# A recurrence over 64 steps: steps 32 to 63 read a 64x64 state instead of all earlier rows

## Chip, cores and metric

One NeuronCore of a Trainium2 chip runs the whole program. The metric is the time of one execution on the device in microseconds; the kernel before was run three times, and one further execution was profiled.

## What is computed

The input is 64 signals of 20000 samples. Each is cut into 158 overlapping frames and transformed (MDCT), which gives `h` of shape 64 x 158 x 128. Here the 64 signals are the time steps of a recurrent layer, and the frames its batch. The two fast-weight scans in the middle matter here:

```python
qkvb = (normed @ W_slow.T).reshape(slen, bsz, H, 5 * D + 2)      # slen 64, bsz 158, H 8, D 64
q, k, rk = softmax(q), softmax(k), softmax(rk)                     # over the last axis
def fw_step(W, inp):                   # first scan: z
    qt, kt, vt, bt = inp
    v_old = einsum('bhij,bhj->bhi', W, kt)
    W = W + (bt * (vt - v_old))[..., :, None] * kt[..., None, :]
    return W, einsum('bhij,bhj->bhi', W, qt)
def rec_step(carry, inp):              # second scan: h
    R, h = carry
    zt, kt, vt, bt = inp               # z, rk, rv, rbeta
    qh = softmax(h)
    v_old = einsum('bhij,bhj->bhi', R, kt)
    R = R + (bt * (vt - v_old))[..., :, None] * kt[..., None, :]
    h = zt + einsum('bhij,bhj->bhi', R, qh)
    return (R, h), h
```

Behind it come an output projection with a residual, a layer norm, and a feed-forward layer with 8 routed experts (two are chosen) and 2 shared ones. All is float32. With u for `bt * (vt - v_old)`, which does not depend on h, step t of the second scan is h(t) = z(t) + the sum over s up to t of u(s) times (rk(s) . softmax(h(t-1))).

## The kernel before

A **chain** is one frame and one head; 160 frames (two of them padding) x 8 heads are 1280 chains. The **tile stage** (`tiles_and_recurrence`) has 80 tiles of two frames. Time and frame lie on the 128 partitions, and a tile makes z, rk and u for its 16 chains with triangular systems on TensorE, in PSUM banks that ACT copies to SBUF. Three banks form a ring; `RING_USES` numbers their uses in a tile, `ring_taker` names the read that a use has to wait for, `take_ring` waits. rk, u and z of a tile are stored to DRAM (`store_rk` L454, and L486, L490) in pieces of 256 bytes.

The **recurrence** (class `Recurrence`) takes chains on the partitions: a pair is 2 groups (g = 0, 1) of 16 frames x 8 heads = 128 chains, so there are 5 pairs. Each group has its own buffers K (rk), U, Z of 64 rows of 64, and `prod`. Step t of a group has four parts:

- KEY (`key_products` L193): `prod<-K,expo`, rows 0 to t of K times e = exp(h(t-1) - max). By DVE for t below 8, by POOL from step 8 on.
- SCORE (`key_scores` L212): DVE sums each row, `scores<-prod`.
- VALUE (`value_products` L199): `prod<-U,scores`, rows of U times their score, written transposed with a stride of t + 2. From step 8 on ACT makes the first (t+1)//6 of these rows (L258), POOL the rest. `z_row` L260 adds the column z(t) x sum(e). `inverse` L218 is 1/sum(e).
- STATE (`state` L226, L230): DVE sums the t + 2 columns, `sums<-prod`, and takes the maximum. On ACT `next_state` makes the shift (L270), the exp with its sum (L273), and h(t) into Z (L277).

`PARTS` lists them in the order t, kind, g, and all engines follow it in order. `part_weight` gives each part a weight; `position` turns a place in a tile into a sum of weights, so the weights set which parts an engine issues between which of its tile operations (`recur` in the bodies of DVE, ACT and POOL). Tiles 0 to 15 run with no recurrence beside them. Tiles 16 to 79 have pairs 0 to 3 beside them, 16 tiles to a pair: steps 0 to 7 (`HEAD_STEPS`) beside the pair's first tile, the rest by weight over 15 tiles. Pair 4 runs beside the first 16 (`BESIDE`) of the 40 batches of `feed_forward`, where ACT's gelu (L1450) shares the engine with it.

SP issues every DMA, in order. In a tile's body it loads the frames of the tile after next, stores rk, res, u and z, and then stores the h rows of the steps done beside this tile (`store_h` L184, after a wait for the last of them). Between pairs `load_pair` L495 waits for all stores of rk, u, z and loads first the 8 head steps, then the other 56.

Of the kernel before, what the change touches and what calls it, by code (L numbers as in the profile page):

```python
# [29 lines left out]
POOL_STEPS = S - POOL_FIRST  # L30
# [6 lines left out]
TURN0, ROUND, KEYS, LAST, TEMP, NORMED, READOUT, RING_USES = 0, 4, 16, 19, 23, 25, 26, 27  # L37
OWN_USES = RING_USES - 4
# [8 lines left out]
def part_weight(kind, t):  # L47
    return (1.0, 1.0, 1.0, 6.0)[kind] + (t + 1) * ((0.35, 1.0, 0.35, 1.0)[kind] if t >= 8 else 1.0) * 0.6
# [50 lines left out]
def by_pool(t):  # L99

    return t >= POOL_FIRST


def act_rows(t):

    return (t + 1) // 6 if by_pool(t) else 0


class Recurrence:
# [4 lines left out]
    def __init__(self, nc, ctx, rk_d, u_d, z_d, h_d):  # L114
        self.rk_d, self.u_d, self.z_d, self.h_d = rk_d, u_d, z_d, h_d
# [10 lines left out]
        self.K = [sb(f"K{g}", [P, S, D]) for g in range(2)]  # L126
        self.U = [sb(f"U{g}", [P, S, D]) for g in range(2)]
        self.Z = [sb(f"Z{g}", [P, S, D]) for g in range(2)]
        self.prod = [sb(f"prod{g}", [P, S + 1, D]) for g in range(2)]
        self.expo = [sb(f"expo{g}", [P, D]) for g in range(2)]  # L130
        self.scores = [sb(f"scores{g}", [P, S]) for g in range(2)]
# [7 lines left out]
        self.h_out = sem("h_out")  # L139
# [17 lines left out]
    def value_rows(self, g, t, a, b):  # L157

        n = t + 2
        return self.prod[g][:].rearrange("p s d -> p (s d)")[:, 0:n * D].rearrange("p (d s) -> p s d", s=n)[:, a:b, :]  # L160

    def load(self, sp, x):

        if not (isinstance(x, int) and x == 0):
# [3 lines left out]
            sp.wait_ge(self.h_out, 32 * PT * x)  # L168
            sp.sem_inc(self.held, 1)
        self.load_steps(sp, x, 0)  # L170
        if not (isinstance(x, int) and x == PAIRS - 1):
            self.load_steps(sp, x, 1)

    def load_steps(self, sp, x, c):
        t, n = ((0, HEAD_STEPS), (HEAD_STEPS, S - HEAD_STEPS))[c]
        for g in range(2):
            for sbuf, dram in ((self.K, self.rk_d), (self.U, self.u_d), (self.Z, self.z_d)):
                sp.dma_start(sbuf[g][:, t:t + n, :].rearrange("p t d -> p (t d)"),
                             self.chains(dram, x, g, t, n)).then_inc(self.loaded[c], 16)

    def store_h(self, sp, x, before, done):

        for g in range(2):
            sp.wait_ge(self.h_ok[g], S * x + done)  # L184
# [48 lines left out]
    def on_dve(self, dve, x, parts):  # L233
        for kind, t, g in parts:
            if kind == KEY:
                if t in (0, HEAD_STEPS):
                    dve.wait_ge(self.loaded[t // HEAD_STEPS], 96 * (x + 1))
                if t == 0:
                    self.start(dve, x, g)
# [1444 lines left out]
```

## Time and profile before

| | us |
|---|---|
| median of 3 runs | 8328.26 (8320.73 to 8330.7) |
| the profiled execution | 8330.32 |
| its span, first to last instruction | 8328.5 |
| end of tile 15, where the first pair's recurrence begins beside the next | 788.7 |
| last h of pairs 0, 1, 2, 3, 4 | 2039.8, 3295.8, 4552.3, 5798.6, 7269.0 |

PE is the TensorE matmul queue, PEld its weight loads, POOL GpSimd, DVE VectorE, ACT ScalarE, SP the queue that issues DMAs. A row names a line, an engine, an operation and its tiles as out<-in. "Busy" is the time in which at least one instruction of the kind was under way; instructions of one engine may overlap by a little, so that many short ones are busy for less than their count times their mean.

### The profile page before, as it was taken

To read this page: it belongs to the slowest core of one execution; us is meant where nothing else is said; L and a number is where in the kernel's file an instruction comes from. 1 tells how busy PE (TensorE), PEld (TensorE's weight loads), DVE (VectorE), ACT (ScalarE), POOL (GpSimd) and SP (SyncE) were. 2 spreads that over 40 slices of the span, in tenths; PEclk is the share of its full clock that TensorE was granted. 3 is DMA by queue.
4 is the path that set the end of the run, shared out by engine and by line. 5 is a ranking of instruction groups with operands and counts; after the bars stand their busy time and mean duration, and the time that the engine had idled before them with its cause. 6 is when DMAs were issued, how large, how long until landed. Compare 5 with 4: busy or idle time off the path is not lost. (4 is left out here: it accounts for less than half of the span.)

```text
span 8328.5 us, 247014 instructions
## 1 busy us (share of the span) xinstructions
PE 5874.8 (71%) x100720; PEld 5072.0 (61%) x100720; DVE 4962.5 (60%) x8175; ACT 4421.4 (53%) x11994; POOL 5326.8 (64%) x1564
## 2 busy tenths in 40 slices
PE   8998766656766666666666666665566666699999
PEld 7777655555655555555555555554455555588888
DVE  3233767766667666667666667665566777722222
ACT  4444655544555444555544555544776665544444
POOL 1000789987789987689987689987467877600000
PEclk9999888778888777888877788777777777799999
DMA  1112100002100002100001100001100000000000
GB/s 29 25 23 82 22 16 19 17 15 77 24 16 18 18 15 64 36 16 18 18 15 50 45 21 18 15 17 49 72 12 15 10 15 10 12 17 18 19 16 13
DMA packets 417695, 213.50 MB, mean 26 GB/s; under 512 B 346762, under 2 KB 406164, under 8 KB 412436
## 3 DMA queue, kind: packets, MB, share of 16 engines
q1 hardware_dynamic: 416660, 198.56, 9.8%
q8 instruction: 789, 12.93, 0.7%
q14 instruction: 246, 2.02, 0.1%
HBM read 104.18 MB, written 94.31 MB: 24 GB/s over the span
## 5 line engine op out<-in xcount | busy, mean ns | idle before, releaser
L193 POOL TENSOR_TENSOR prod<-K,expo 128x576 f32<-128x576 f32 (+43 forms) x560 | 2866.1, 5135 | 604.3 <-ACT expo L273 602.5
L199 POOL TENSOR_TENSOR prod<-U,scores 128x512 f32<-128x512 f32 (+40 forms) x560 | 2128.6, 3865 | 125.5 <-DVE scores L212 125.5
L212 DVE TENSOR_REDUCE scores<-prod 128x1 f32<-128x64 f32 (+46 forms) x640 | 1478.6, 2317 | 1022.3 <-POOL prod L193 1021.9
L226 DVE TENSOR_REDUCE sums<-prod 128x64 f32<-128x128 f32 (+46 forms) x640 | 1523.7, 2381 | 481.1 <-POOL prod L199 266.5
L1396 PE MATMUL ffn_up<-ffn_x2T,ffn_w 128*128 128x256 f32 x3200 | 893.6, 421 | 379.7 <-ACT ffn_hid L1450 379.6
L623 PE MATMUL xps<-X,PQ 64*64 64x64 f32 x20480 | 930.5, 238 | 295.2 <-ACT PQ L977 266.6
L623 PEld LDWEIGHTS xps<-X,PQ 64*64 64x64 f32 x20480 | 819.7, 152 | 399.6 <-issue 399.0
L650 PE MATMUL ring<-PQ 64*64 64x64 f32 x20480 | 924.0, 232 | 193.5 <-ACT kqT L962 182.3
L1450 ACT ACTIVATE ffn_hid<-ffn_up,ffn_b 128x256 f32<-128x256 f32 x1600 | 692.8, 473 | 658.4 <-PE ffn_up L1396 649.6
L258 ACT ACTIVATE prod<-U,scores 128x64 f32<-128x64 f32 x3170 | 853.0, 403 | 329.6 <-DVE scores L212 328.8
L1407 PEld LDWEIGHTS ffn_dn<-ffn_w,ffn_hid 128*128 128x128 f32 x6400 | 906.2, 220 | 104.5 <-ACT ffn_hid L1450 50.6
L1407 PE MATMUL ffn_dn<-ffn_w,ffn_hid 128*128 128x128 f32 x6400 | 910.8, 303 | 63.2 <-ACT ffn_hid L1450 46.6
L646 PE MATMUL ring<-PQ 64*64 64x64 f32 x15360 | 665.2, 225 | 404.9 <-ACT PQ L973 393.7
L650 PEld LDWEIGHTS ring<-PQ 64*64 64x64 f32 x20480 | 812.5, 148 | 202.5 <-issue 202.4
L1396 PEld LDWEIGHTS ffn_up<-ffn_x2T,ffn_w 128*128 128x128 f32 x3200 | 594.8, 207 | 542.8 <-ACT ffn_hid L1450 474.8
L1107 POOL TENSOR_TENSOR soft<-expd,rowinv 128x512 f32<-128x512 f32 x240 | 247.4, 1047 | 918.3 <-DVE rowinv L821 917.8
L646 PEld LDWEIGHTS ring<-PQ 64*64 64x64 f32 x15360 | 573.1, 139 | 423.3 <-issue 421.9
L270 ACT ACTIVATE shift<-minus_max,einv 128x1 f32<-128x1 f32 x630 | 184.9, 294 | 1048.9 <-DVE minus_max L230 1047.9
L973 ACT COPY PQ<-ring 128x512 f32<-128x512 f32 x960 | 548.1, 585 | 280.5 <-PE ring L650 280.3
L1471 POOL TENSOR_TENSOR ffn_rstd<-ffn_vareps,ffn_minus_half 128x2 f32<-128x2 f32 x40 | 27.7, 692 | 1023.9 <-DVE ffn_vareps L1501 1023.0
L984 ACT COPY X<-xps 128x512 f32<-128x512 f32 x960 | 559.5, 585 | 177.0 <-PE xps L623 171.6
L1525 DVE SCALAR_TENSOR_TENSOR ffn_acc<-ffn_dn,ffn_cw,ffn_acc 128x128 f32<-128x128 f32 x800 | 242.2, 343 | 688.1 <-PE ffn_dn L1407 687.6
(116 smaller groups left out, 8420.1 us busy)
## 6 DMA issues: line engine op xcount, KB each, us to landing
rk_scratch<-soft SPq DMA_DIRECT2D x160, 128.0 KB, 2.6
u_scratch<-X SPq DMA_DIRECT2D x160, 128.0 KB, 2.7
z_scratch<-zrow SPq DMA_DIRECT2D x160, 128.0 KB, 2.8
ffn_hs<-h_scratch SPq DMA_DIRECT2D x160, 128.0 KB, 2.8
K<-rk_scratch SPq DMA_DIRECT2D x10, 1792.0 KB, 19.4
U<-u_scratch SPq DMA_DIRECT2D x10, 1792.0 KB, 23.5
Z<-z_scratch SPq DMA_DIRECT2D x10, 1792.0 KB, 27.0
frames<-in_frames SPq DMA_DIRECT2D x80, 96.0 KB, 2.8
```

The costliest lines, as they stand in the source:

```text
L193: eng.tensor_tensor(self.prod[g][:, 0:n, :], self.K[g][:, 0:n, :], self.expo[g][:].unsqueeze(1).to_broadcast([P, n, D]), ALU.mult).then_in ...
L199: eng.tensor_tensor(self.value_rows(g, t, m, n), self.U[g][:, m:n, :], self.scores[g][:, m:n].unsqueeze(2).to_broadcast([P, n - m, D]), AL ...
L212: dve.tensor_reduce(self.scores[g][:, 0:n], self.prod[g][:, 0:n, :], AX_X, ALU.add).then_inc(self.score_ok[g], 1)
L226: dve.tensor_reduce(self.sums[g][:, t % 2, :], self.value_rows(g, t, 0, n + 1).rearrange("p s d -> p d s"), AX_X, ALU.add).then_inc(self.s ...
L258: act.activation(self.value_rows(g, t, row, row + 1).rearrange("p s d -> p (s d)"), self.U[g][:, row, :], ACT.Identity, scale=self.scores[ ...
L623: return pe.matmul(xps[u // 2][w, h, :], Q[u][w, n, :], rhs, start=False, stop=last, skip_group_check=True)
L646: pe.matmul(bank[w, n * S:(n + 1) * S], Q[u][w, n, :], PW[u][w, n, :], start=True, stop=True)
L650: sq = pe.matmul(bank[w, (4 + n) * S:(5 + n) * S], PW[u][w, n, :], Q[u][w, n, :], start=True, stop=True)
L984: act.copy(X[s][:], xps[s][:]).then_inc(x_ok, 1)
L1396: pe.matmul(up[slot][:, 0:T], w1[:, e, f * P:(f + 1) * P], x2T[par][:], start=True, stop=True)\
L1407: last = pe.matmul(dn[e % 2][:, k * IN:(k + 1) * IN], hid[e % 2][:, f, k * P:(k + 1) * P], w2[:, e, f, :], start=(f == 0), stop=(f == FC - 1))
L1450: act.activation(hid[e % 2][:, f, :], up[n % 3][:, 0:T], ACT.Gelu, bias=b1[:, n:n + 1])\
```

## The change

From step 32 on, a step no longer reads all earlier rows of K and U. The sum of the outer products of rk and u over the first 32, 40, 48 and 56 steps (`LEVELS`) is a 64x64 state per chain. TensorE makes all four in the tile stage (`make_levels`), ACT copies them (`copy_level`), SP stores them to a new DRAM tensor of 4 x 160 x 8 x 64 x 64 (`store_levels`). A step t of 32 or more takes the state of its octave of steps, multiplied by e (60 rows by POOL, 4 by ACT), and treats only the 1 to 8 steps since then, its tail, as before (keys by POOL, scores by DVE, value rows by ACT). DVE's sum then runs over 64 + tail + 1 columns. `KEY` now holds POOL's and ACT's state products; POOL has no VALUE part there.

K and U keep 32 rows; from step 40 on their space holds every second state, `SA` the others. Z is a ring of 32 rows. At the end of each octave `end_octave` stores its h rows, loads the state and tail of a later octave, and the z rows four octaves ahead, after a wait for the store of the h rows that lay there. Since the tile stage reuses `soft` early, SP copies rk to `rkrow` for `make_levels`. The ring gets 33 uses, two of them unused. The weights are new (0.5 + 0.03t, 0.35 + 0.065(t + 1), 2.3 from step 32), and some tile operations on DVE and POOL move by a few hundredths of a tile.

```diff
@@ weights
-    return (1.0, 1.0, 1.0, 6.0)[kind] + (t + 1) * ((0.35, 1.0, 0.35, 1.0)[kind] if t >= 8 else 1.0) * 0.6
+    return 0.5 + 0.03 * t if t < POOL_FIRST else 0.35 + 0.065 * (t + 1) if t < STATE_FIRST else 2.3
...
@@ class Recurrence
+    def end_octave(self, sp, x, m):
+        rows = slice(OCTAVE * (m % RESIDENT), OCTAVE * (m % RESIDENT + 1))
+        for g in range(2):
+            sp.wait_ge(self.h_ok[g], S * x + OCTAVE * (m + 1))
+            sp.sem_inc(self.held, 1)
+            sp.dma_start(self.chains(self.h_d, x, g, OCTAVE * m, OCTAVE),
+                         self.Z[g][:, rows, :].rearrange("p t d -> p (t d)")).then_inc(self.h_out[g], 16)
+            n = m + 2 - RESIDENT
+            if 1 <= n < len(LEVELS):
+                self.load_state(sp, x, g, n)
+            if 2 <= n < len(LEVELS):
+                self.load_tail(sp, x, g, n)
+        if m < RESIDENT:
...
+    def state_products(self, pool, x, t, g):
+        n, m = tail(t), ACT_STATE_ROWS
+        pool.wait_ge(self.hexp_ok[g], (S - 1) * x + t)
+        pool.tensor_tensor(self.tailprod[g][:, 0:n, :], self.tail_of(g, t, 0),
+                           self.expo[g][:].unsqueeze(1).to_broadcast([P, n, D]), ALU.mult).then_inc(self.kprod_ok[g], 1)
+        pool.tensor_tensor(self.value_columns(g, t, m, D), self.state_of(g, t)[:, m:D, :],
+                           self.expo[g][:, m:D].unsqueeze(2).to_broadcast([P, D - m, D]), ALU.mult)\
+            .then_inc(self.uprod_ok[g], 1)
...
+    def state_columns(self, act, x, t, g):
+        if tail(t) == 1:
+            act.wait_ge(self.octave_in[g][LEVELS.index(t)], 64 * (x + 1))
+        act.wait_ge(self.hexp_ok[g], (S - 1) * x + t)
+        for e in range(ACT_STATE_ROWS):
+            self.scaled_column(act, g, t, e, self.state_of(g, t)[:, e, :], self.expo[g][:, e:e + 1])
...
@@ on_act
-            if kind == VALUE:
-                self.z_row(act, x, t, g)
+            if kind == KEY and state_form(t):
+                self.state_columns(act, x, t, g)
+            elif kind == VALUE:
+                self.last_columns(act, x, t, g)
...
@@ tensor
+            def make_levels(i):
+                pe.wait_ge(rkrow_in, 16 * (i + 1))
+                pe.wait_ge(x_ok, 12 * i + 12)
+                for n, t in enumerate(LEVELS):
+                    bank = take_ring(i, LEVEL + n)
+                    pe.sem_inc(held_pe, 1)
+                    for h in range(H):
+                        for w in range(2):
+                            rows = slice(w * S, w * S + t)
+                            last = pe.matmul(bank[CHAINS[w], h * D:(h + 1) * D], rkrow[rows, h * D:(h + 1) * D],
+                                             X[1][rows, h, :], start=True, stop=True)
+                    last.then_inc(ring_full, 1)
...
                 if rest is not None:
                     start_x(rest)
+                make_levels(i)
...
@@ sync, body and load_pair
+                if rest is not None:
+                    keep_rk(rest)
+                store_levels(i)
                 if k is not None:
-                    recurrence.store_h(sp, x, steps_done(position(k, 0.0)), steps_done(position(k, 1.0)))
+                    recurrence.end_octaves(sp, x, steps_done(position(k, 0.0)), steps_done(position(k, 1.0)))
...
+                sp.wait_ge(s_out, 32 * len(LEVELS) * PT * (x + 1))
+                sp.sem_inc(held, 1)
                 recurrence.load(sp, x)
...
@@ scalar, end of body
                 copy_z(i)
-                recur(x, k, 0.975, 1.000)
+                for n in range(len(LEVELS)):
+                    recur(x, k, 0.975 + 0.005 * n, 0.980 + 0.005 * n)
+                    copy_level(i, n)
+                recur(x, k, 0.995, 1.000)
```

## Rows read from the trace of the kernel before

**Rows 1.** The page, part 1: busy us, share of the span, instructions.

```profile
PE 5874.8 (71%) x100720; PEld 5072.0 (61%) x100720; DVE 4962.5 (60%) x8175; ACT 4421.4 (53%) x11994; POOL 5326.8 (64%) x1564
```

**Rows 2.** Windows by stage, us of the span; busy us (instructions) in each.

```profile
core 0: us, PE busy (x) PEld busy (x) DVE busy (x) ACT busy (x) POOL busy (x), PEclk, DMA share, GB/s
200.00:788.70 588.70, 540.54 (x14038) 468.62 (x14035) 173.06 (x527) 285.25 (x564) 50.30 (x61) 0.98 0.13 23
2042.20:2122.90 80.70, 52.19 (x1124) 44.38 (x1123) 47.27 (x143) 41.47 (x126) 6.37 (x7) 0.81 0.47 173
2122.90:2435.20 312.30, 212.79 (x4454) 181.26 (x4454) 213.12 (x360) 179.68 (x563) 269.10 (x117) 0.80 0.10 20
2435.20:3295.80 860.60, 560.21 (x12333) 480.70 (x12329) 598.30 (x711) 431.17 (x1299) 783.28 (x183) 0.81 0.09 17
5877.80:6285.10 407.30, 251.04 (x1214) 213.13 (x1215) 236.45 (x413) 305.86 (x679) 257.84 (x102) 0.76 0.06 15
6285.10:7269.00 983.90, 611.44 (x3204) 524.45 (x3203) 743.28 (x865) 601.17 (x1462) 749.87 (x139) 0.77 0.05 12
7269.00:8325.50 1056.50, 1001.94 (x6582) 902.19 (x6582) 281.73 (x1216) 509.38 (x1099) 15.88 (x23) 0.96 0.07 17
```

**Rows 3.** ACT's copy of z, six plain tiles: ns min/median/max, first, last start.

```profile
L994 ACT COPY zrow<-ring x6: 586/586/587, 503.9 to 740.7; 128x512 f32<-128x512 f32 x6
```

**Rows 4.** Groups by line, steps 32 to 63: busy us, mean ns, idle before.

```profile
L193 POOL TENSOR_TENSOR prod<-K,expo 128x2112 f32<-128x2112 f32 (+31 forms) x64 | 431.8, 6767 | 22.7 <-ACT expo L273 22.3
L199 POOL TENSOR_TENSOR prod<-U,scores 128x1920 f32<-128x1920 f32 (+26 forms) x64 | 315.5, 4993 | 0.0
L226 DVE TENSOR_REDUCE sums<-prod 128x64 f32<-128x2176 f32 (+31 forms) x64 | 220.7, 3449 | 59.3 <-POOL prod L199 41.9 <-issue 15.6 <-ACT prod L260 1.8
L212 DVE TENSOR_REDUCE scores<-prod 128x33 f32<-128x2112 f32 (+31 forms) x64 | 216.7, 3386 | 150.4 <-POOL prod L193 150.4
...
L258 ACT ACTIVATE prod<-U,scores 128x64 f32<-128x64 f32 x490 | 127.9, 401 | 53.1 <-DVE scores L212 53.1
```

**Rows 5.** Timeline of PE, a plain tile: start us, us, records.

```profile
744.75 2.89 PE L660 MATMUL ring<-masks,PQ 64*64 64x64 f32 x64 [2.20 <-issue]
...
750.98 0.63 PE L646 MATMUL ring<-PQ 64*64 64x64 f32 x16
751.45 0.63 PE L650 MATMUL ring<-PQ 64*64 64x64 f32 x16
...
764.84 0.38 PE L521 MATMUL ab<-mdct,frames 128*128 128x128 f32 x2
```

**Rows 6.** DMA issues, whole span: count, KB each, median us to landing.

```profile
u_scratch<-X SPq DMA_DIRECT2D x160, 128.0 KB, 2.7
```

**Rows 7.** Groups by shape, second pair: busy us, mean ns of one.

```profile
L193 POOL TENSOR_TENSOR prod<-K,expo 128x3840 f32<-128x3840 f32 x2 | 16.6, 8326 | 0.0
...
L199 POOL TENSOR_TENSOR prod<-U,scores 128x3456 f32<-128x3456 f32 x2 | 12.8, 6480 | 0.0
...
L199 POOL TENSOR_TENSOR prod<-U,scores 128x1216 f32<-128x1216 f32 x2 | 6.0, 3103 | 0.0
...
L193 POOL TENSOR_TENSOR prod<-K,expo 128x576 f32<-128x576 f32 x2 | 2.8, 1404 | 23.1 <-ACT expo L273 23.1
...
L226 DVE TENSOR_REDUCE sums<-prod 128x64 f32<-128x4160 f32 x2 | 9.0, 4485 | 1.7 <-POOL prod L199 1.7
```

**Rows 8.** Timeline of ACT about step 56: start us, us, records.

```profile
3009.13 2.33 ACT L258 ACTIVATE prod<-U,scores 128x64 f32<-128x64 f32 x9 [0.52 <-DVE scores L212]
...
3020.87 0.29 ACT L270 ACTIVATE shift<-minus_max,einv 128x1 f32<-128x1 f32 x1 [8.74 <-DVE minus_max L230]
3021.20 0.44 ACT L273 ACTIVATE expo<-sums,shift,einv 128x64 f32<-128x64 f32 x1
```

**Rows 9.** Timelines of SP and DVE where the first pair begins.

```profile
788.83 2.19 SPq L490 DMA_DIRECT2D z_scratch<-zrow  x2
...
802.74 0.11 DVE L204 MEMSET expo<- 128x64 f32 x1 [6.51 <-DMA Z<-z_scratch]
```

## What the change is expected to do, and how that is worked out

> **What bounds the kernel now.** Read the shares first. PE, the busiest engine, has 71% of the span [rows 1], so the stages have to be told apart before anything is costed. The windows by stage do that [rows 2]; the three beside a pair begin and end at the last `Z<-sums` of steps 7, 31 and 63 of the second pair. Plain tiles (0 to 15) keep PE busy for 540.5 of 588.7 us: PE bounds them, and one lasts 236.8 / 5 = 47.4 us [rows 3]. Beside a pair PE has fallen to 65% while POOL is busy for 269.1 of 312.3 us (steps 8 to 31) and 783.3 of 860.6 us (steps 32 to 63): from step 8 on POOL bounds, and the span is 1.16 and 1.10 times its busy time. The head (steps 0 to 7, all on DVE) takes 80.7 us with no engine full: a chain of short operations. In the feed-forward stage beside the last pair neither is full, POOL 749.9 and ACT 601.2 of 983.9 us. The remaining 24 batches are PE's again.
>
> Who waits for whom agrees: the late rows show DVE waiting for POOL's key products (150.4 us) and POOL hardly waiting at all, 22.7 us [rows 4].
>
> **How the work is laid out anew.** Parts are dealt to tiles by weight. After the head the new weights are, per part, 24 x 0.35 + 0.065 x (9 + ... + 32 = 492) = 40.4 for steps 8 to 31 and 32 x 2.3 = 73.6 for the rest, 114.0 over 15 tiles. So steps 8 to 31 take 5.3 tiles (by the old weights 4.0) and steps 32 to 63 take 9.7 (11.0), 3.3 steps a tile. In the feed-forward stage, over 16 batches, it is 5.67 (now 4.25) and 10.33.
>
> **Term 1, the four states in the tile stage.** They add 4 x 16 matmuls of 64 columns. Eight such matmuls (16 records, two to a matmul) start 0.47 us apart [rows 5], so a state takes 0.94 us and four take 3.8. Four ACT copies of 0.59 us [rows 3] run beside them; the last must be read before the next tile's first turn, whose bank it holds, which adds some 0.4 us. Sum +4.2 us a tile. Lower end 2 us: PE already waits 2.20 us there for nothing the profile shows [rows 5], and part may hide in it. Upper end 8.5 us: matmuls over 32, 40, 48 or 56 rows appear nowhere in the trace, so twice the price, plus the last copy. I take 4.2, since the 64-row matmuls of the read-out are the nearest in every other way. Sixteen plain tiles: **+67 us** (32 to 136).
>
> Each tile gets eight more stores of 128 KB and one copy of 256 KB. SP spends 0.7 to 1.1 us on the issue of such a store [rows 9], 6 to 9 us in all; queued behind them is the load of the next frames, which PE wants only after its second round, 23 us into a plain tile (from 741.3, where zrow is read, to 764.8) [rows 3, 5]. The stores themselves land in 2.7 us each for the like of u [rows 6], 22 us one after another in a tile of over 50: costed at nothing; without that cover the state copies, which wait for the stores of the tile before, would hold PE's banks. As to the size of the pieces (256 bytes, as in the u stores): the Trainium skill, DMA: Bandwidth & Descriptors, section Specifications, wants at least 512 bytes in a piece for line rate. By it even doubled stores (44 us in a tile) stay covered, which no run here shows yet.
>
> **Term 2, steps 32 to 63 beside tiles.** POOL now spends (431.8 + 315.5) / 32 = 23.4 us a step on its two groups [rows 4]. New is one product of 60 rows (64 less ACT's 4), 3840 elements, written with a stride of 66 to 73. The nearest row is the value product of 3456 elements, stride 65, in 6.480 us: 1.88 ns an element [rows 7]. I take that: 7.2 us. Upper end 8.33 us, the key product of exactly 3840 elements; far end 2.55 ns, the value product of 1216 elements at stride 23 (9.8 us). The tail's key product has 4.5 rows on average: by 576 elements in 1.404 and 3840 in 8.326 us it is 0.79 us. Sum 8.0 us a group, **16.0 a step**, and 4.1 us of tile work (50.3 us over 12.4 plain tiles) spread over 3.3 steps, 1.25: 17.25 us.
>
> DVE: a score of 4.5 rows takes some 0.45 us (288 elements at the sum's 1.08 ns, and a start), a sum over 69.5 columns 4448 x (4.485 / 4160) = 4.80 us [rows 7]: 10.5 us a step where it has 437.4 / 32 = 13.7. ACT makes 9.5 columns instead of 490 / 64 + 1 = 8.7, at 0.25 us each (nine in 2.34 us, [rows 8]): +0.2 us a group.
>
> What is late next? ACT's order. Its state columns stand behind next_state of both groups, so group 0's sum waits for zrow: after group 1's exp come 4 + 4 state columns (2 us), 5.5 last columns (1.4), then for group 1 5.5 more (1.4 and 0.2 to finish), the sum 4.8, the maximum 0.22, shift 0.29, exp 0.44 [rows 8], and some 1.0 for reading exp's sum, Z and the hand-overs: 11.8 us. The tile's own ACT work goes between: 285.25 / 12.4 = 23.0 us a tile plus 2.4, 7.7 a step, of which six of the eight places lie in this loop: 5.8. That makes 17.6 us. PE's path, 47.4 + 4.2 = 51.6 us a tile, is 15.6 a step. So three loops of 17.3, 17.6 and 15.6 us stand beside each other in engines that all work in order. Now only one is near the period, and span over POOL is 1.10 to 1.16. I take 1.18: **20.5 us a step, 656 us** for 860.6. Lower end 18.5 (1.07), upper 24.5 (POOL at 1.18 over 8.33 us gives 23.1; more waits the rest).
>
> **Steps 8 to 31.** No operation changes. POOL has 269.1 + 1.3 x 4.1 = 274 us, PE's path 5.3 x 51.6 = 273; at 1.15 it is 316 us where it is 312.3. **Head:** +4.2, and the pair's loads go out later, since load_pair also waits for the last states' stores (3.8 of PE, a copy, two issues, 2.7 to land: about 10 us). At the first pair DVE sat idle for 6.5 us before its first step, waiting for these loads [rows 9], so that is on the path: 94.9 us for 80.7. The other loads (states, tails, z rows) are issued within a tile of an octave's end and wanted 8 steps, 164 us, later: nothing.
>
> A pair: 94.9 + 316 + 656 = 1067 us for 80.7 + 312.3 + 860.6 = 1253.6. Four pairs: 4 x -186.7 = **-747 us**.
>
> **Term 3, feed-forward with the last pair.** In the early window ACT is the busiest engine (305.9 of 407.3 us), since gelu and exp share it. A batch's own ACT work is 509.4 / 24 = 21.2 us [rows 2]. Early: 305.9 + 1.42 x 21.2 = 336 us at today's share of 0.75: 448 us, +41. Late: 601.2 - 30 + 14 (54 columns more) = 585 us; POOL falls from 749.9 to about 515 and no longer leads. At ACT's 0.75 of the early window: 780 us, -204. The loads are 10 us later. Sum **-153 us** (-60 to -235, for a late share of 0.67 to 0.83).
>
> **Sum.** The profiled execution has a span of 8328.5 us and 1.8 around it, 8330.3, within 0.03% of the median 8328.26. 8330.3 + 67 - 747 - 153 = 7497, say **7500 us**.
>
> **Rivals.**
> (A) *The loops interlock less*: period 18.5 us and the feed-forward share 0.83. 7500 - 4 x 32 x 2 - 82 = 7160. For it: POOL today is at 1.10. Against: ACT and PE were far from the period then.
> (B) *POOL's new product at the price of its key products*: 8.33 us, 2 x 1.13 x 32 x 1.18 = 85 us a pair, 7840. For it: the product at stride 23 costs 2.55 ns. Against: the row at stride 65, the nearest in size and stride, has 1.88. The Trainium skill, GPSIMD Engine Reference, section 3.1, has 4497 ns for 2048 fp32 elements; an estimate by it is 8.4 us for the product and 7860 for the whole, beside this rival; the product itself no run here shows yet.
> (C) *ACT's order becomes the bound*: each wait for a maximum or a score also holds a PSUM copy, so PE's path stretches, period 24.5: 7500 + 512 = 8010. For it: ACT idled 8.74 us before a shift with copies queued behind it [rows 8].
> (D) *A state or z row comes late*: SP reaches end_octaves only at a tile's end. Twenty us for each of three loads in five pairs is +300: 7800. Against: 8 steps of lead.
> (E) *Slower than before*: a group's own chain (0.79 + 7.2 + 4.8 + 0.22 + 0.29 + 0.63 + 0.5 = 14.4 us) and PE's path (15.6 us a step) fail to overlap at all, because ACT stands in the one while the other needs it: 30 us a step, 7500 + 128 x 9.5 = 8720. It decides from the period at which 4 x (94.9 + 316 + 32p - 1253.6) + 67 - 153 is zero, p = 27 us. Today's is 26.9, with an own chain of 18.6 us of POOL and DVE work [rows 4] and 1.6 more, and PE still gets along beside it; that speaks against.
>
> **Chances.** Forecast 0.58 (its own range 7250 to 7750), A 0.13, B 0.12, C 0.10, D 0.03, E 0.04. A range from 7150 to 7860 takes in the forecast, A, B and D and leaves out C and E, 0.14 with a little of the tails. A change below 0.2%, 17 us, could hardly be told from none; only a thin slice between C and E lies there, 0.01. Faster 0.95, slower 0.04.
>
> **What would show it.** The POOL product on 128x3840 at 7.2 us (B: 8.3); `Z<-sums` of one group 20 to 21 us apart from step 32 on (A 18.5, C 24.5); plain tiles of 51.6 us; POOL's share there near 85% of the late window; no DMA named before the state product; late batches near 76 us. A period of 27 or more, or plain tiles above 56 us, would make the forecast wrong; so would a head over 110 us.

## The result, and the profile after

The changed kernel takes 8085.66 us (median of 4 runs, 8081.61 to 8097.74) against 8329.48 for the kernel before; the ratio is 0.9711, 95% interval 0.9695 to 0.9728. The direction was as forecast, but 7500 was far too low, and 8086 lies above the range.

```profile
PE 6099.3 (75%) x110960; PEld 5314.3 (66%) x110960; DVE 4380.2 (54%) x8175; ACT 4626.6 (57%) x12582; POOL 4108.8 (51%) x1564
```

The page, part 1, of the changed kernel. POOL has lost 1218 us of work and DVE 582 [rows 1]; PE has gained 225, ACT 205. The span fell by only 249.

```profile
core 0: us, PE busy (x) PEld busy (x) DVE busy (x) ACT busy (x) POOL busy (x), PEclk, DMA share, GB/s
200.00:884.90 684.90, 618.13 (x16067) 542.38 (x16064) 182.39 (x546) 322.84 (x631) 54.46 (x65) 0.96 0.25 45
2074.70:2173.30 98.60, 61.16 (x1356) 53.43 (x1353) 47.38 (x143) 45.25 (x132) 5.82 (x7) 0.76 0.49 159
2173.30:2507.90 334.60, 270.78 (x6588) 234.56 (x6585) 230.56 (x408) 217.91 (x645) 270.97 (x122) 0.91 0.26 51
2507.90:3264.60 756.70, 534.35 (x12066) 464.16 (x12062) 477.77 (x668) 432.69 (x1332) 538.98 (x177) 0.83 0.23 53
5711.00:6148.30 437.30, 301.70 (x1608) 260.03 (x1608) 251.38 (x478) 332.82 (x745) 258.85 (x104) 0.81 0.08 21
6148.30:7017.80 869.50, 546.96 (x2808) 462.24 (x2808) 562.81 (x801) 574.07 (x1448) 502.37 (x137) 0.76 0.09 29
```

The windows by stage, the same stages as in [rows 2] without the last (columns: us, then busy us of PE, PEld, DVE, ACT and POOL with instructions, PE's granted clock, DMA share, GB/s).

| stage | before | forecast | after |
|---|---|---|---|
| tiles 0 to 15, end of the last | 788.7 | +67 | 884.9, +96 |
| head, from the end of the tile before | 80.7 | 94.9 | 98.6 |
| steps 8 to 31 beside tiles | 312.3 | 316 | 334.6 |
| steps 32 to 63 beside tiles | 860.6 | 656 | 756.7 |
| feed-forward, steps 8 to 31 | 407.3 | 448 | 437.3 |
| feed-forward, steps 32 to 63 | 983.9 | 780 | 869.5 |

The fourth row carries the miss: 756.7 / 32 = 23.6 us a step where 20.5 was forecast, 100 us a pair, 400 in all. PE is busy for 71% of that window, POOL for 71%, DVE for 63%, ACT for 57%: no engine is full.

```profile
L285 POOL TENSOR_TENSOR prod<-KU,expo 128x3840 f32<-128x3840 f32 x32 | 229.9, 7183 | 0.0
L285 POOL TENSOR_TENSOR prod<-SA,expo 128x3840 f32<-128x3840 f32 x32 | 229.6, 7174 | 0.0
...
L283 POOL TENSOR_TENSOR tailprod<-tailKU,expo 128x320 f32<-128x320 f32 x8 | 7.0, 871 | 20.3 <-ACT expo L374 20.3
...
L283 POOL TENSOR_TENSOR tailprod<-tailKU,expo 128x256 f32<-128x256 f32 x8 | 5.8, 731 | 31.7 <-ACT expo L374 31.7
...
L312 DVE TENSOR_REDUCE sums<-prod 128x64 f32<-128x4224 f32 (+7 forms) x64 | 305.9, 4779 | 74.2 <-issue 40.5 <-ACT prod L339 33.7
```

Groups in the second pair, by shape (POOL) and by line (DVE) (busy us, mean ns of one). The sizes are as forecast: the state product takes 7.17 to 7.18 us (7.2), a tail's key product with 4 and 5 rows 0.73 and 0.87 (0.79 for 4.5), DVE's sum 4.78 (4.80). By the Trainium skill, GPSIMD Engine Reference, section 3.1, the product would have been an estimated 8.4 us; the trace has 7.2, and the measurement decides. So the work of a step was sized rightly, and the miss must lie in the order and the waits.

```profile
3024.57 0.19 ACT L374 ACTIVATION_READ_ACCUMULATOR expo<-sums,shift,einv 128x1 f32 x1
3024.66 0.33 ACT L378 ACTIVATE Z<-sums,einv 128x64 f32<-128x64 f32 x1
...
3026.34 0.59 ACT L1144 COPY zrow<-ring 128x512 f32<-128x512 f32 x1
3030.64 0.59 ACT L1150 COPY level<-ring 128x512 f32<-128x512 f32 x1 [3.72 <-PE ring L848]
...
3033.59 0.58 ACT L1150 COPY level<-ring 128x512 f32<-128x512 f32 x1 [0.35 <-PE ring L848]
3035.03 0.37 ACT L1117 COPY PQ<-ring 128x256 f32<-128x256 f32 x1 [0.86 <-PE ring L796]
...
3039.36 0.63 ACT L1104 ACTIVATE expd<-expd 128x512 f32<-128x512 f32 x1 [1.77 <-DVE expd L951]
3039.90 1.83 ACT L339 ACTIVATE prod<-tailKU,scores 128x64 f32<-128x64 f32 x7
3041.57 0.40 ACT L339 ACTIVATE prod<-Z,esum 128x64 f32<-128x64 f32 x1
...
3047.30 0.29 ACT L371 ACTIVATE shift<-minus_max,einv 128x1 f32<-128x1 f32 x1 [2.03 <-DVE minus_max L316]
```

The timeline of ACT at the end of a late tile. A part of the miss can be read here. The stretch from group 1's exp to group 0's z column takes 10.9 us on the mean (table below) and 17 at this place, where the tile ends. Group 1's exp is over at 3024.7. Group 0's last columns (`tailKU,scores` and the z column) begin only at 3039.90, 15 us later. ACT does little in between: it waits 3.72 us for the first state's bank, copies z and four states, waits for the next tile's first turns (0.86) and for DVE's shifted rows (1.77). DVE can't make group 0's sum before that z column, and the next maximum reaches ACT at 3047.3. ACT is idle for much of the time and is still what the step waits for.

### The profile page after: what moved, and what is told of

The parts are those of the page before. It is cut to its first block and busy times, and to the rows that moved or that the text cites. A ratio compares the mean times of both kernels' runs of the same rounds, so it can differ in the third digit from the quotient of the medians.

```text
span 8079.8 us, 271556 instructions
## 1 busy us (share of the span) xinstructions
PE 6099.3 (75%) x110960; PEld 5314.3 (66%) x110960; DVE 4380.2 (54%) x8175; ACT 4626.6 (57%) x12582; POOL 4108.8 (51%) x1564
## 5 line engine op out<-in xcount | busy, mean ns | idle before, releaser
L312 DVE TENSOR_REDUCE sums<-prod 128x64 f32<-128x4288 f32 (+31 forms) x640 | 1948.9, 3045 | 533.4 <-issue 280.7
L285 POOL TENSOR_TENSOR prod<-KU,expo 128x3840 f32<-128x3840 f32 x160 | 1147.7, 7173 | 0.0
L285 POOL TENSOR_TENSOR prod<-SA,expo 128x3840 f32<-128x3840 f32 x160 | 1146.8, 7167 | 0.0
L1611 ACT ACTIVATE ffn_hid<-ffn_up,ffn_b 128x256 f32<-128x256 f32 x1600 | 692.8, 471 | 640.2 <-PE ffn_up L1557 632.0
L270 POOL TENSOR_TENSOR prod<-KU,expo 128x576 f32<-128x576 f32 (+11 forms) x240 | 708.8, 2966 | 529.8 <-ACT expo L374 528.8
L283 POOL TENSOR_TENSOR tailprod<-tailKU,expo 128x64 f32<-128x64 f32 (+7 forms) x320 | 256.0, 800 | 1187.7 <-ACT expo L374 1187.7
L298 DVE TENSOR_REDUCE scores<-prod 128x1 f32<-128x64 f32 (+31 forms) x320 | 396.6, 1249 | 319.1 <-POOL prod L270 318.6
```

The costliest lines, as they stand in the source:

```text
L270: eng.tensor_tensor(self.key_rows(g, n), self.KU[g][:, 0, 0:n, :], self.expo[g][:].unsqueeze(1).to_broadcast([P, n, D]), ALU.mult).then_in ...
L285: pool.tensor_tensor(self.value_columns(g, t, m, D), self.state_of(g, t)[:, m:D, :], self.expo[g][:, m:D].unsqueeze(2).to_broadcast([P, D ...
L298: dve.tensor_reduce(self.scores[g][:, 0:n], self.tailprod[g][:, 0:n, :] if state_form(t) else self.key_rows(g, n), AX_X, ALU.add).then_inc ...
L312: dve.tensor_reduce(self.sums[g][:, t % 2, :], self.value_columns(g, t, 0, columns(t)).rearrange("p s d -> p d s"), AX_X, ALU.add).then_in ...
L1611: act.activation(hid[e % 2][:, f, :], up[n % 3][:, 0:T], ACT.Gelu, bias=b1[:, n:n + 1])\
```

## Experiments

The suspects at first were POOL's work itself, tile operations that wait behind POOL's products, and the order of ACT's columns. Each kernel was run once, with a profile, and the last one, the best version, four times. The four runs of the changed kernel differ by up to 16 us, and kernels whose plain tiles are the changed kernel's end tile 15 between 884.9 and 899.0 us, so a difference of some 25 us in the whole says little. "Late" is steps 32 to 63 of the second pair beside tiles, and each fence is that window of the kernel (columns as above).

**The states alone.** The kernel before, with `make_levels`, `copy_level`, `keep_rk` and `store_levels` added and nothing reading the states.

```diff
@@ kernel before
+                make_levels(i)
...
+                for n in range(len(LEVELS)):
+                    recur(x, k, 0.975 + 0.005 * n, 0.980 + 0.005 * n)
+                    copy_level(i, n)
...
+                    keep_rk(rest)
+                store_levels(i)
```

> The kernel before, plus the making, copying and storing of the four states, which nothing reads; the steps are those of before. Plain tiles: 47.4 us before, 53.4 with the change; all theories want about 53.4 here. Beside a pair the theories differ. If the states' TensorE work is hidden there behind the 78 us that POOL sets (what the prediction assumed), the whole is 16 x 6 = 96 us slower plus about 10 us at each of five loads: about 8475 us. If it interlocks with the steps, each of the 64 tiles beside a pair pays its 6 us too: about 8860 us.

Measured 8628.18 us beside 8333.04 before, +295.

```profile
2608.00:3494.20 886.20, 606.48 (x13741) 527.46 (x13737) 598.77 (x711) 457.63 (x1343) 784.50 (x183) 0.81 0.18 33
```

The last plain tile ended at 892.0, 103 us later than in the kernel before. Steps 8 to 31 take 324.2 us (312.3 in [rows 2]) and the late window 886.2 (860.6); the rest is loads that leave some 11 us later at each pair. Neither expectation holds: the 6 us that the states cost a plain tile would be 66 us over the 11 tiles of the late window, and 26 come through. Steps 8 to 31 pay 12 us for the states here, over 4 tiles; in the changed kernel they have 5.3 tiles beside them.

**POOL's product at half length.** 30 of the 60 rows; the other 30 columns are set to zero once, in DVE's prologue, and not written again (the expectation has "old values"). DVE sums as many columns as before.

```diff
-        pool.tensor_tensor(self.value_columns(g, t, m, D), self.state_of(g, t)[:, m:D, :],
-                           self.expo[g][:, m:D].unsqueeze(2).to_broadcast([P, D - m, D]), ALU.mult)\
+        e = m + 30
+        pool.tensor_tensor(self.value_columns(g, t, m, e), self.state_of(g, t)[:, m:e, :],
+                           self.expo[g][:, m:e].unsqueeze(2).to_broadcast([P, e - m, D]), ALU.mult)\
```

> The changed kernel, but POOL's state product takes 30 of the 60 rows (the other 30 columns hold old values), so that one takes about 3.7 us instead of 7.2. If POOL's length per step still sets the period (23.6 us from step 32 on, of which POOL works 16.0), it falls by most of 7 us, to 17 or 18: four pairs save 4 x 32 x 6 = 770 us and the whole is near 7250. If ACT's order (state columns and last columns behind both exps) sets it, the period stays above 22 and the whole above 7950. If the tile's small POOL operations queued behind products cost the one long step in a tile (28 to 31 us among 19 to 23), only that one shortens, by about 4 us a tile: 4 x 9.7 x 4 = 155 us, about 7930.

```profile
2479.50:3197.00 717.50, 523.36 (x12053) 454.82 (x12050) 476.98 (x668) 431.51 (x1331) 318.94 (x177) 0.85 0.24 56
```

Measured 7887.95 us. POOL's work in the late window fell from 539.0 to 318.9 us, the window from 756.7 to 717.5: 220 us of POOL's time are worth 39. POOL's work doesn't set the period. The 39 us are 4 a tile, as the theory of small operations behind products forecast, but not in the way it said, by one long step in each tile: of the eight steps above 26 us in the changed kernel's late window three fell by 6.6 to 6.8 us and five did not get shorter. So POOL's products can be behind a part of the 100 us by which the window missed its forecast, and most of it lies elsewhere; the order of ACT's columns was the next suspect.

**The softmax scalings on DVE.** `normalise` leaves POOL's body, where it stands between products, and follows DVE's row sums.

```diff
@@ vector, sums(j, n)
+                dve.wait_ge(rowinv_ok, 3 * j + n + 1)
+                dve.tensor_tensor(soft[:, n, :].rearrange("p (h d) -> p h d", h=H),
+                                  expd[:, n, :].rearrange("p (h d) -> p h d", h=H),
+                                  rowinv[:, n, :].unsqueeze(2).to_broadcast([P, H, D]), ALU.mult)\
+                    .then_inc(soft_ok, 1)
@@ gpsimd: normalise is gone
```

> The changed kernel with the three softmax scalings of a tile on DVE, right behind the row sums, instead of on POOL between its products (0.69 us each for such a DVE operation, by expd). Theory 1, the tile's small operations wait behind 7 us products on POOL, and TensorE, ACT's copies and the z column with them: the long step of each tile goes, some 5 us in each of the tiles beside a pair, 64 x 5 = 320 us less, about 7760. Theory 2, ACT's order of columns sets the period: no gain, and DVE has 2 us more a tile: 8085 to 8200.

```profile
2557.70:3340.20 782.50, 546.12 (x12096) 476.31 (x12094) 547.02 (x698) 433.16 (x1332) 515.01 (x147) 0.80 0.22 51
```

Measured 8208.97 us, 123 slower; the late window grew by 26 us (782.5). This looks like the end of the theory that tile operations wait behind POOL's products, but the edit did not take that wait away:

```profile
L977 DVE TENSOR_TENSOR soft<-expd,rowinv 128x512 f32<-128x512 f32 x39 | 27.0, 692 | 2.3
L977 DVE TENSOR_TENSOR soft<-expd,rowinv 128x512 f32<-128x512 f32 x30 | 71.0, 2368 | 2.4 <-DVE rowinv L971 0.5
...
2563.27 7.42 POOL L285 TENSOR_TENSOR prod<-SA,expo 128x3840 f32<-128x3840 f32 x1
...
2564.59 6.52 DVE L977 TENSOR_TENSOR soft<-expd,rowinv 128x512 f32<-128x512 f32 x1
```

The first row is of this kernel's plain tiles, the second of its late window, then two records of POOL's and DVE's timelines there. A scaling on DVE takes 0.69 us in the plain tiles and 2.37 us on the mean in the late window, up to 6.80. The one that begins at 2564.59, inside a product, ends at 2571.11, 0.4 us after the product's recorded end. All 59 scalings of the kernel that begin inside a product end 0.40 to 0.44 us after it. (DVE's shift of the exponent, `expd<-ab,rowmax`, of the same size but with an operand in PSUM, never takes more than 0.69 us.) So the scalings still wait for products, now with DVE standing still, and the run can't decide. Only the half product says something of that theory.

**State columns earlier on ACT.**

```diff
@@ on_act
-            if kind == KEY and state_form(t):
-                self.state_columns(act, x, t, g)
-            elif kind == VALUE:
+            if kind == VALUE:
                 self.last_columns(act, x, t, g)
             elif kind == STATE:
                 self.next_state(act, x, t, g)
+                if t + 1 < S and state_form(t + 1):
+                    self.state_columns(act, x, t + 1, g)
```

> The changed kernel, but ACT makes the four state columns of a group right after that group's own exp and h, not after the other group's. Theory 2 (ACT's order sets the period from step 32 on): 1 us of columns leaves the way from the second exp to each zrow, 2 us for both groups, 32 x 5 x 2 = 320 us less, about 7770. Theory 1 (tile operations behind POOL's products) wants no more than 60 us less: 8025 or above.

```profile
2513.70:3268.10 754.40, 534.07 (x12082) 463.24 (x12080) 477.31 (x667) 434.29 (x1328) 538.47 (x177) 0.83 0.23 53
```

Measured 8110.3 us, 25 more, of which 20 lie in the late feed-forward window (889.0); the late window is 754.4 for 756.7. So the order of ACT's own columns costs nothing: a column taken out of the stretch before the z column is replaced by waiting (10.9 us in both kernels, table below). The suspects so far were all things that the engines do. The timeline of ACT above shows what they have to get past: tile operations that wait for PE. That made theory W: a loop of a step takes its own operations plus that share of the tile's path which is placed between them. (By W as it stands this run, too, should have gained 1 us a step.)

**The places of the parts.** The change had also made the four kinds of part weigh the same. Before, state and score had most (35.4 and 30.4 at t = 48), key and value little (11.3 each). The new weights are for key, score, value and state; the change has 2.3 for each. A weight is the stretch of the tile that lies between one part and the next. With four equal kinds, six of eight places, so six eighths of the tile's path, lie between group 1's exp (STATE) and its z column (VALUE). By the weights of before it was 0.73 to 0.74, so the change hardly moved this share.

```diff
+    if t >= STATE_FIRST:
+        return (0.25, 0.25, 3.7, 5.0)[kind]
```

> The changed kernel; from step 32 on the weights of the four kinds of part are 0.25, 0.25, 3.7 and 5.0 (key, score, value, state) instead of 2.3 each. Their sum is the same, so each tile has the same steps beside it; only the places of the parts among ACT's, DVE's and POOL's tile operations move. Theory W: from the exp of group 1 to its z column, ACT passes six of the eight places, and what stands there is not ACT's own work (5.8 us of it) but the tile's path, PE and all, 53.4 / 3.3 = 16.2 us a step: 11.8 + 6/8 x 16.2 = 23.9 us, as measured (23.6). Here the stretch holds (5 + 4 x 0.25 + 3.7) / 18.4 = 0.53 of it: 11.8 + 8.5 = 20.3 us, 105 us less a pair, and the whole near 7600. Rival R: a step is as long as the tile path plus the times that ACT stands waiting for a maximum; places only move the waits: within 60 us of 8086.

```profile
2446.40:3136.80 690.40, 508.50 (x12006) 440.88 (x12002) 476.31 (x663) 427.66 (x1329) 540.69 (x177) 0.88 0.25 58
```

Measured 7792.4 us: 293 less, with every instruction the same and the same steps beside each tile; 265 of it lie in the late windows of the four pairs, 45 in the late feed-forward window, and the rest takes 17 back. The late window is 690.4 us, 21.6 a step. PE is busy for 508.5 us of it as against 534.4, at a granted clock of 0.88 as against 0.83. How much of the gain PE's faster clock gives back in turn was not isolated; its busy time differs by 26 us of the window's 66. The other way (3.9, 3.9, 0.7, 0.7):

> The same the other way: weights 3.9, 3.9, 0.7, 0.7 from step 32 on, sum unchanged. Theory W: 0.7 + 4 x 3.9 + 0.7 = 17 of 18.4 of the tile's path now lies between exp and z column, 15.0 us: 26.8 us a step, 102 us more a pair, the whole near 8500. Rival R: within 60 us of 8086.

```profile
2630.40:3503.10 872.70, 549.14 (x12160) 477.30 (x12156) 479.06 (x668) 442.79 (x1334) 537.83 (x177) 0.77 0.20 47
```

Measured 8601.17 us, 27.3 a step: slower than the kernel before. Over the three kernels the share of the tile's path between exp and z column is 0.53, 0.75 and 0.92, and the step 21.6, 23.6 and 27.3 us. Theory W gave 20.3, 23.9 and 26.8. The signs hold, but the slow case is worse than it says (+3.6 us for +2.9) and the good one gains less (-2.1 for -3.6). Rival R, places only move waits, is out by 300 and 500 us.

**How the share behind value and behind state divides.** 0.25, 0.25, 5.4, 3.3 and 0.25, 0.25, 2.0, 6.7.

> As weight_on_value_state (0.25, 0.25, 3.7, 5.0: 687 us for steps 32 to 63, 7792 us in all), but 0.25, 0.25, 5.4, 3.3. Theory W counts two loops. Group 1, exp to z column: T + 2K + 2S + V = 9.7 of 18.4 in both. Group 0: 2T + 2K + 2S = 11.0 of 18.4 there, 7.6 here; with 10.2 us beside it that loop is 19.9 there and 16.9 here, both below group 1's 20.3. So no change: 675 to 700 us, 7750 to 7840 in all.

> The same with 0.25, 0.25, 2.0, 6.7. Group 1's loop is again 9.7 of 18.4, but group 0's is 14.4 of 18.4: 10.2 + 0.78 x 16.2 = 22.9 us, so that it leads: 733 us for steps 32 to 63 and 46 us more a pair than with 3.7 and 5.0, about 7980 in all. If only group 1's stretch mattered, 7790.

```profile
2493.60:3219.30 725.70, 528.46 (x12038) 458.25 (x12034) 476.38 (x667) 428.63 (x1330) 539.56 (x177) 0.84 0.23 55
```

```profile
2467.90:3160.70 692.80, 511.07 (x11935) 443.79 (x11929) 475.95 (x663) 427.70 (x1328) 541.85 (x177) 0.87 0.25 58
```

Measured 7964.53 and 7870.3 us. Neither does what the two loops say: with more behind value the late window is 725.7 us, where 675 to 700 was expected, and with more behind state it is 692.8, where 733 was. (The second kernel's 78 us more than 7792.4 are for 42 in the late feed-forward window and for 12 in the plain tiles.) Where the time lies can be read from the traces of ACT and DVE: us, means over steps 33 to 62 of the second pair, the first column being the share of the tile's path placed between group 1's exp and group 0's z column.

| kernel (weights key, score, value, state) | share | group 1's exp to group 0's z column | to the start of group 0's sum | both sums, to group 1's next exp | step |
|---|---|---|---|---|---|
| 0.25, 0.25, 5.4, 3.3 | 0.23 | 5.5 | 4.6 | 12.7 | 22.8 |
| 0.25, 0.25, 3.7, 5.0 | 0.33 | 6.5 | 2.1 | 13.1 | 21.7 |
| 0.25, 0.25, 2.0, 6.7 | 0.42 | 7.7 | 0.6 | 13.4 | 21.6 |
| changed kernel, 2.3 each | 0.63 | 10.9 | 1.3 | 11.7 | 23.8 |
| 3.9, 3.9, 0.7, 0.7 | 0.89 | 16.0 | 0.2 | 11.3 | 27.5 |
| changed kernel, columns earlier | 0.63 | 10.9 | 1.2 | 11.8 | 23.8 |
| changed kernel, half product | 0.63 | 10.5 | 0.4 | 11.7 | 22.5 |

The stretch up to group 0's z column goes with the share, as W has it: a line through the first five rows has a slope of 16.2 us for the whole tile's path, and 53.4 / 3.3 is 16.2. At a share of nothing it leaves 1.2 us, not the 3.4 us of ACT's own columns in that stretch, so these lie mostly in time in which ACT would wait anyway. What W leaves out is the rest of the step. The two groups' sums of 4.8 us follow each other on DVE, so that group 1's sum starts 4.1 us after its z column in the changed kernel. And tile operations moved away from the first stretch return here: with 5.4 behind value DVE reaches group 0's sum only 4.6 us after the z column.

**Does POOL come back into the loop?** The good weights and the half product.

> The weights 0.25, 0.25, 3.7, 5.0 and POOL's product over 30 of the 60 rows (30 columns hold old values). Without the weights this halving saved 39 us a pair in steps 32 to 63 and 198 us in all. The step there is now 21.5 us, of which POOL works 17.3 with its tile operations. If ACT's order and the tile's path are still all of it, the halving saves as little as before, 30 to 45 us a pair, 7600 in all; if POOL's length has come back into the loop, 2 us a step or more: 65 to 100 us a pair, 7350 to 7480 in all.

```profile
2419.40:3080.20 660.80, 504.91 (x12000) 437.40 (x11994) 475.09 (x663) 427.34 (x1330) 320.77 (x177) 0.89 0.26 60
```

Measured 7620.04 us. In the late window the halving now saves 690.4 - 660.8 = 30 us, where it saved 39 before: POOL's length has not come back into the loop. Of the 172 us in all, 55 lie in the late feed-forward window (824.2 to 768.8), where POOL's length counts for more.

**The states' matmuls.** One head of eight.

```diff
-                    for h in range(H):
+                    for h in range(1):
```

> The changed kernel with one head of eight in each state's matmuls (the states of seven heads are not made; copies and stores are as they were). PE has 7/8 of about 4 us less a tile. Plain tiles 53.4 to about 50. Theory W: a step's share of the path falls by 3.6 / 3.3 = 1.1 us, six eighths of it count: 0.8 us x 32 = 26 us a pair. If PE's path as a whole set the time beside a pair, 3.6 x 16 = 58 us a pair. With 16 plain tiles (58 us): 7920 by W, 7800 by the other. Were the copies and stores of the states the cost, nothing beside the plain tiles would move.

```profile
2445.60:3191.80 746.20, 511.21 (x11018) 434.85 (x11014) 477.57 (x668) 431.17 (x1331) 538.69 (x177) 0.81 0.23 54
```

Measured 7963.98 us. The late window is 10.5 us shorter (756.7 to 746.2): W's 26 us was too high, and the theory that PE's whole work counts is further off still. The last plain tile ends at 852.3 instead of 884.9, 2.0 us a tile, though some 3.5 us of PE's work went. PE's timeline between two plain tiles says why, first of the changed kernel, then of this one (columns: start us, us, engine, line, operation, out<-in, count, idle before and its releaser):

```profile
565.27 4.09 PE L848 MATMUL ring<-X,rkrow 32*64 32x64 f32 x128
573.30 1.98 PE L796 MATMUL ring<-masks,PQ 64*64 64x64 f32 x32 [3.94 <-issue]
```

```profile
547.08 0.71 PE L848 MATMUL ring<-X,rkrow 32*64 32x64 f32 x12
548.18 0.33 PE L848 MATMUL ring<-X,rkrow 56*64 56x64 f32 x4 [0.40 <-ACT level L1150]
552.83 3.47 PE L796 MATMUL ring<-masks,PQ 64*64 64x64 f32 x60 [4.32 <-issue]
```

The four states are 128 records in 4.09 us (3.8 forecast). Then PE waits 3.94 us for nothing the profile shows, where it waited 2.20 [rows 5]. With one head, 16 records, it waits 4.32, so the number of matmuls ahead doesn't make the wait. I had hoped that wait might hide the states. It grew by 1.7 us instead, and 4.1 + 1.7 are 5.8 of the 6.0 us that a plain tile has more. The wait goes with ACT's last copy in the tile, of z before and of the fourth state now. At the turns of the plain tiles' loop the next tile's first matmul starts 2.8 to 3.5 us after the end of that copy in the kernel before, 2.7 to 3.3 in the changed one and 3.1 to 3.6 in this one. From tile 0 to 1 and from 15 to 16, which are written out and no turn of a loop, it starts 0.14 us after it in the last two. The copy used to end 1.3 us before PE's last matmul and now ends 0.6 after it. What the 3 us at a turn are spent on stays open.

**Sharing below step 32.** For steps 0 to 31 the kinds share as before the change.

> The changed kernel; for steps 0 to 31 the four kinds of part share the weight as they did before the change (key and value little, score and state much), the sum per step being the new one. Steps 0 to 7 took 59.7 us beside a tile before and 65.3 after, steps 8 to 31 took 313 and 334, with the same operations. If the even sharing of the weights costs there too, these go back by 5 and 11 us a pair, the rest being the states' own work: about 8020. If the states' matmuls and copies are all of it, no change: 8086.

```profile
2115.70:2176.80 61.10, 33.64 (x787) 29.38 (x789) 40.39 (x119) 32.13 (x102) 6.01 (x7) 0.77 0.37 136
2176.80:2517.10 340.30, 276.51 (x6638) 240.35 (x6634) 230.87 (x409) 219.91 (x646) 271.57 (x122) 0.91 0.26 50
```

Measured 8100.43 us. The first row is the head from its first h on, 61.1 us where the changed kernel has 64.6 (2173.3 - 2108.7); steps 8 to 31 (second row) take 340.3 against 334.6. The kernels that leave these steps as they are in the changed one have 64.4 to 67.5 and 331.7 to 337.9 us. So the old sharing helps the head and brings the middle nothing. What the middle has lost against the kernel before may be the states' work and the path of 1.3 more tiles beside it; beyond the 12 us of the unread states no run isolates it.

**The best version.** The weights of above from step 32 on, the old sharing for steps 0 to 7.

```diff
+    if t >= STATE_FIRST:
+        return (0.25, 0.25, 3.7, 5.0)[kind]
+    if t < POOL_FIRST:
+        share = [c + (t + 1) * 0.6 for c in (1.0, 1.0, 1.0, 6.0)]
+        return flat * 4 * share[kind] / sum(share)
```

> The weights 0.25, 0.25, 3.7, 5.0 from step 32 on (7792 us in one run), and for steps 0 to 7 the sharing among kinds of before, which brought the head from 65.3 to 61.9 us in another run; steps 8 to 31 stay even, since the sharing of before made them 7.6 us longer. Four pairs save 3.4 us each: about 7780 us, ratio to before 0.935. If the head's gain is only passed on into a wait for what follows, 7792.

```profile
2044.30:2107.20 62.90, 35.38 (x787) 31.33 (x789) 40.36 (x119) 32.10 (x102) 5.99 (x7) 0.73 0.40 146
2443.40:3134.10 690.70, 509.22 (x11998) 444.14 (x11992) 476.31 (x663) 427.61 (x1329) 540.83 (x177) 0.87 0.25 58
```

Measured 7797.11 us (median of 4, 7783.67 to 7800.45), ratio to the kernel before 0.9361, interval 0.9345 to 0.9378. Its head from the first h on (first row) takes 62.9 us, 61.1 with the old sharing up to step 31 and 64.6 in the changed kernel, but the whole is the same as with the late weights alone within the spread of the runs. It beats both kernels. The weights took 293 us off the changed kernel, more than the whole change had brought (244). What other weights would do for the kernel before was not run.

## Why the prediction was wrong

- **What bounds the kernel now, and the durations: right.** POOL's product, the tail, the score, the sum and the columns came out within 5%. "Costed at nothing" held for the DMAs too: the DMA share in the plain tiles went from 0.13 to 0.25, no engine waited for a DMA there, and the state stores land as the u stores did [rows 6]:
```profile
s_scratch<-level SPq DMA_DIRECT2D x640, 128.0 KB, 2.8
```

The row is from the transfers of the changed kernel (issue, count, KB each, median us to landing). The Trainium skill, DMA: Bandwidth & Descriptors, section Specifications, wants pieces of 512 bytes for line rate; these are of 256, like the u stores, and stayed covered all the same. No run here has larger pieces to compare with.

- **Term 1: mis-sized.** +4.2 us a plain tile, measured 6.0: the matmuls 4.1 for 3.8, the last copy and PE's wait at the loop's turn 1.7 for 0.4. +96 for +67.
- **Term 2: this step failed.** It reads: "The tile's own ACT work goes between: 285.25 / 12.4 = 23.0 us a tile plus 2.4, 7.7 a step, of which six of the eight places lie in this loop: 5.8. That makes 17.6 us." The six of eight places were right. The sum has two faults. First, what lies in the places is not ACT's busy time but the time that ACT needs to get through them, and that goes with the tile's path: by the table 16.2 us for a whole step's share of it, not 7.7. From group 1's exp to its z column the sum has 5.0 us of columns and 5.8 of tile work, 10.8; measured 13.7 (10.9 to group 0's z column and 2.8 from there). Second, behind the z column the sum has group 1's own sum, maximum, shift and exp, 6.8 us; measured 10.1. There the wait for group 0's sum, which stands ahead on the same engine, was put at nothing: group 1's sum starts 4.1 us after its z column. The two make 2.9 + 3.3 of the 6.2 us between 17.6 and 23.8. W's own sum, 11.8 + 6/8 of 16.2 = 23.9 against 23.6 measured, is right in part by luck: it has 17.1 us up to the z column and 6.8 behind it. The weights show the first fault by experiment: shares of 0.53, 0.75 and 0.92 gave 21.6, 23.6 and 27.3 us. The second is read from the traces; no run changed it. I had both numbers, ACT's work and PE's path, and put them side by side as two loops where one contains the other. The factor 1.18, above the 1.10 and 1.16 of the rows, stood in for both.
- **Steps 8 to 31: mis-sized**, +22 us for +4 a pair. 12 of it are about what the states cost beside 4 tiles (the run with unread states). The remaining 10 were not isolated; going back to the old sharing of the weights did not remove them.
- **Head and loads: right**, 98.6 for 94.9.
- **Term 3: mis-sized.** Late 869.5 for 780 (and the far end of the term's range is -228 by its own share of 0.83, not -235): ACT's share there is 0.66, not 0.75. The better weights bring it to 824.2, the half product to 768.8 on top, so places and POOL's length both count; how much of the 90 us each explains was not isolated. Early 437.3 for 448.
- **Sum of the misses** for four pairs: 4 x (100 + 19 + 4) = 492, plain tiles 29, feed-forward 89 - 11 = 78: 600, which is 7497 + 600 = 8097, against 8086.
- **Rivals.** A, loops that interlock less, fell by the period of 23.6 us. B fell by the product's 7.2 us. C (ACT's order, 24.5 us a step, 8010) was the nearest in mechanism and period and had 0.10. D: no state, tail or z load is named among the waits of the late window, only frames, for which PE waited twice, 5.5 us in all. The weights 3.9, 3.9, 0.7, 0.7 came nearest to E, own chain and tile path failing to overlap: 27.3 us, past its turning point of 27, and the kernel was slower than before.

## What to carry to other kernels

When two streams of work are interleaved by hand on engines that work in order, the cost of putting an operation between two others is not its duration but the time until the engine gets past it: here 16.2 us a step for tile work of which ACT itself does 7.7. Count, for each loop of the latency-bound stream, which share of the other stream's path lies inside it, and place operations so that the share is small where the loop is waiting for that engine. Do this before taking work off engines: here the same instructions ran in 7792, 8086 and 8601 us by the weights alone.

## What the runs showed of the hardware

- Matmuls over 32 to 56 rows cost about what those over 64 do (128 records in 4.09 us, 0.51 us for 16; 16 of 64 rows start 0.47 us apart [rows 5]), so a shorter contraction brought nothing.
- POOL's product with the e broadcast along the row and a strided output took 7.18 us for 3840 elements, the key product with e repeated for each row and a contiguous output 8.33 [rows 7].
- PE's wait at the turn of the plain tiles' loop grew from 2.20 to 3.94 us with the four states ahead of it, and was 4.32 us with an eighth of their matmuls. In all three kernels PE went on 2.7 to 3.6 us after ACT's last copy at a turn, and 0.14 us after it in written-out code of the last two.
- A DVE scaling of 128x512 with both operands in SBUF took 0.69 us in plain tiles. When it began inside one of POOL's products of 3840 elements it lasted until 0.40 to 0.44 us after the product, up to 6.80 us in the late window (59 cases in the run with the scalings on DVE); a DVE operation of the same size with an operand in PSUM stayed at 0.69.
